# A two-block convolution and FFN kernel: the convolution's taps made by transfers inside SBUF, and the order of work around them

## What was changed

The three tiles of the composed kernel are kept in windows 3, 7 and 11 of the taps. Six transfers from SBUF to SBUF for each half fill the other windows, each moving rows by 32, 64 or 96 up or down; VectorE writes zeros into the parts that none of them reaches, at the start. The tensor in DRAM, its zeros, the store and the loads are gone. As the second block's composed kernel now lands where the first block's taps are read, its step (1,4) and the copy behind it are put after the first two groups of the first block's convolution, and the order of the network's stages and the convolution's groups is written anew. The second block's transfers are issued as soon as its kernel is kept.

```diff
-        h = sb("h", [P, 7, TOK])
+        h = sb("h", [P, 4, TOK])
...
         taps = sb("taps", [P, WINDOWS, TOK])
+        h3 = taps[:, J - 1::J, :]
...
-                    dve.wait_ge(S.kernel_out[hh], 16)
+                    dve.wait_ge(S.taps_in[hh], TAPS_IN)
...
-        def store_kernel(sp, L, hh):
+        def shift_taps(sp, L, hh):
+
             half = slice(hh * HN, (hh + 1) * HN)
+            sp.wait_ge(taps_zeroed, 3)
             sp.wait_ge(sems[L].kept, len(STEPS) - 1 + hh)
-            sp.dma_start(kernel_rows[L][ZERO_ROWS:KERNEL_ROWS, half].rearrange("(k p) t -> p k t", p=P),
-                         h3[:, :, half]).then_inc(sems[L].kernel_out[hh], 16)
-
-        def load_taps(sp, L, g):
-
-            if g % 2 == 0:
-                sp.wait_ge(sems[L].kernel_out[g // 2], 16)
-            windows = bass.AP(tensor=kernel_rows[L].tensor, offset=g * P,
-                              ap=[[TOK, P], [CH * TOK, WINDOWS], [1, P]])
-            sp.dma_start(taps[:, :, g * P:(g + 1) * P], windows).then_inc(sems[L].taps_in[g], 16)
+            for by in SHIFTS:
+                n = WINDOWS // J - (by < 0)
+                to, at = (CH * by, 0) if by > 0 else (0, -CH * by)
+                m = P - CH * abs(by)
+                first = J - 1 - by
+                sp.dma_start(taps[to:to + m, first:first + J * (n - 1) + 1:J, half], h3[at:at + m, 0:n, half]
+                             ).then_inc(sems[L].taps_in[hh], 16)
...
-                pe.wait_ge(X.taps_in[g], 16)
+                pe.wait_ge(X.taps_in[g // 2], TAPS_IN)
...
                 step(pe, 1, 3)
+                pe.wait_ge(N.kept, 3)
+                convolve(pe, 0, 0)
+                net_products(pe, 0, 3)
+
+                pe.wait_ge(N.kept, 4)
+                convolve(pe, 0, 1, range(0, 2))
+                net_products(pe, 0, 4)
+                convolve(pe, 0, 1, range(2, GB))
                 step(pe, 1, 4)
                 step_end(pe, 1, 4)
-                net_products(pe, 0, 3)
-                convolve(pe, 0, 0)
-                net_products(pe, 0, 4)
-
-                pe.wait_ge(N.kept, 4)
-                convolve(pe, 0, 1, range(0, 2))
                 net_products(pe, 0, 5)
-                convolve(pe, 0, 1, range(2, GB))
...
+                for w in range(J - 1):
+                    V.memset(taps[0:P - CH * (w + 1), w, :], 0.0).then_inc(taps_zeroed, 1)
...
                 keep(dve, 1, 3)
-                keep(dve, 1, 4)
                 net_values(dve, 0, link, 3)
                 net_values(dve, 0, link, 4)
+                keep(dve, 1, 4)
                 rows_low_parts(dve, 0)
```

More of the change, by code:

```diff
@@ L77 @@
 ALL = BLOCKS * LAYERS
-ZERO_ROWS = (J - 1) * CH
-KERNEL_ROWS = ZERO_ROWS + 3 * P
+SHIFTS = (1, 2, 3, -1, -2, -3)
 PAIRS = ALL // 2
@@ L127, in __init__ @@
         self.kept = sem("kept")
-        self.zeros_out = sem("zeros_out")
-        self.kernel_out = [sem(f"kernel_out{hh}") for hh in range(2)]
-        self.taps_in = [sem(f"taps_in{g}") for g in range(SUBS)]
+        self.taps_in = [sem(f"taps_in{hh}") for hh in range(2)]
         self.x_in = [sem(f"x_in{part}") for part in range(3)]
@@ L206, in build @@
         group_tables = top.enter_context(nc.semaphore("group_tables"))
+        taps_zeroed = top.enter_context(nc.semaphore("taps_zeroed"))
         lift2_padded = top.enter_context(nc.semaphore("lift2_padded"))
@@ L210, in build @@
         x1_rows = nc.dram_tensor("x1_rows", [TB, CH, J, NBLK], F32, kind="Internal").ap()
-        kernel_rows = [nc.dram_tensor(f"kernel_rows_{L}", [KERNEL_ROWS, TOK], F32, kind="Internal").ap()
-                       for L in range(BLOCKS)]
         const = sb("const", [P, CONST_COLS])
@@ L254, in build @@
         bd = sb("bd", [P, LAYERS * KT, P])
-        h = sb("h", [P, 7, TOK])
+        h = sb("h", [P, 4, TOK])
         seeds = (h[:, 0, :], second_seed[:])
         r0, h1b = [t[0:KT * CH] for t in seeds], [t[KT * CH:P] for t in seeds]
-        h1a, h2a, h2b, h3 = h[:, 1, :], h[:, 2, :], h[:, 3, :], h[:, 4:7, :]
+        h1a, h2a, h2b = h[:, 1, :], h[:, 2, :], h[:, 3, :]
         taps = sb("taps", [P, WINDOWS, TOK])
+        h3 = taps[:, J - 1::J, :]
         xin = sb("xin", [P, TB, NBLK + 2])
@@ L562, in keep @@
             last.then_inc(X.kept, 1)
-        def store_kernel(sp, L, hh):
+        def shift_taps(sp, L, hh):
             half = slice(hh * HN, (hh + 1) * HN)
+            sp.wait_ge(taps_zeroed, 3)
             sp.wait_ge(sems[L].kept, len(STEPS) - 1 + hh)
-            sp.dma_start(kernel_rows[L][ZERO_ROWS:KERNEL_ROWS, half].rearrange("(k p) t -> p k t", p=P),
-                         h3[:, :, half]).then_inc(sems[L].kernel_out[hh], 16)
-        def load_taps(sp, L, g):
-            if g % 2 == 0:
-                sp.wait_ge(sems[L].kernel_out[g // 2], 16)
-            windows = bass.AP(tensor=kernel_rows[L].tensor, offset=g * P,
-                              ap=[[TOK, P], [CH * TOK, WINDOWS], [1, P]])
-            sp.dma_start(taps[:, :, g * P:(g + 1) * P], windows).then_inc(sems[L].taps_in[g], 16)
+            for by in SHIFTS:
[5 more added lines that the diff above has]
+                             ).then_inc(sems[L].taps_in[hh], 16)
+        TAPS_IN = 16 * len(SHIFTS)
         edge_sems = [EdgeSems(top, nc, L) for L in range(BLOCKS)]
@@ L865, in _ @@
                 sp.dma_start(lifts[1][:], d["lifts"][1]).then_inc(N.lift_in, 16)
-                sp.wait_ge(zeroed, 3)
+                sp.dma_start(xin[:, :, 0:NBLK], d["xc"]).then_inc(S.x_in[0], 16)
                 for L in range(BLOCKS):
[L868 to L879, removed]
+                    for hh in range(2):
+                        shift_taps(sp, L, hh)
                 sp.dma_start(up_raw, d["up"]).then_inc(N.up_in, 16)
@@ L886, in _ @@
                 sp.dma_start(bd[:], d["bd"][1]).then_inc(N.net_in, 16)
[L887 to L890, removed]
                 def store_x1(s):
```

## The computation

```python
# four layers: same, upsample with blur, same, blur with downsample
out = x
for i, typ in enumerate(TYPES):
    out = _layer(out, style, weights[i], biases[i], mod_w[i], mod_b[i], typ)
...
x = x + ffn0(cond0(x))      # silu(gate) * up, then down; inner width 1376 (two halves)
x = x + ffn1(cond1(x))      # channels permuted, 16 heads of up, gelu, down, permuted back
```

## The kernel as it stood

| what | value |
|---|---|
| time, median of 3 | 203.66 us |
| the profiled execution | 204.02 us |
| its span on the slowest core (5) | 202.2 us |
| spans of the 8 cores | 197.9 to 202.2 us |
| TensorE busy on the slowest core | 189.0 us, 93% |
| VectorE, ScalarE, GpSimd busy | 89.6, 57.3, 73.3 us |
| taps<-kernel_rows | 8 transfers of 768 KB, median 14.4 us to landing |
| kernel_rows<-h (composed kernel) | 4 transfers of 384 KB, median 4.2 us to landing |
| kernel_rows<-h (zeros) | 2 transfers of 192 KB |
| first to last start of the matmuls on taps | 45.0 to 169.3 us |

### Profiler output for the unedited kernel

One profiled execution on the slowest core, in us unless ns is written; L12 is line 12 of the kernel. 1 busy time (PEld: TensorE's weight loads), 2 busy tenths in 40 slices (PEclk: granted clock), 3 DMA queues, 4 the chain that ended last, 5 costly groups with the idle time before them and its releaser, 6 DMA issues.

```text
span 202.2 us, 2532 instructions; the slowest of 8 cores (197.9 to 202.2 us)
## 1 busy us (share of the span) xinstructions
PE 189.0 (93%) x972; PEld 145.4 (72%) x972; DVE 89.6 (44%) x195; ACT 57.3 (28%) x97; POOL 73.3 (36%) x71
## 2 busy tenths in 40 slices
PE   6969990799999999999999999999999999999993
PEld 6927560679887888888888888877889997646452
DVE  0786589843552333032730321431523647754224
ACT  7104460000531431236212331004000045465630
POOL 3185899200000446754967519992000000000000
PEclk9996999579999999999999999999999999999999
DMA  4999963993496899999702000000144210000005
GB/s 115 252 303 295 297 231 91 259 281 115 135 277 160 213 222 276 253 300 253 233 10 106 0 0 0 3 0 0 54 134 123 69 41 0 3 0 0 0 3 207
DMA packets 22940, 26.86 MB, mean 133 GB/s; under 512 B 1392, under 2 KB 17520, under 8 KB 22544
## 3 DMA queue, kind: packets, MB, share of 16 engines
q1 hardware_dynamic: 19792, 18.24, 32.1%
q10 hardware_dynamic: 3136, 8.46, 13.7%
HBM read 22.63 MB, written 4.06 MB: 132 GB/s over the span
## 4 chain that ended last, share of the span: by engine, by line
PE 86%; DVE 9%; issue 2%; DMA 2%; ACT 1%; DVEq 0%
PE bank L842 15%; PE bank L843 15%; PE bank L844 15%; PE bank L770 9%; PE bank L1092 5%; PE bank L1135 4%; DVE net_two L676 3%; PE bank L598 3%; PE bank L511 2%; PE bank L1105 2%; PE bank L512 2%; PE bank L1122 2%; DMA style<-in_style 2%; PE bank L1108 2%; DVE rows L747 1%
## 5 line engine op out<-in xcount | busy, mean ns | idle before, releaser
L838 POOL TENSOR_TENSOR u_lo<-raw,u_hi 128x1024 fp32r<-128x1024 f32 (+1 forms) x11 | 26.3, 2390 | 50.5 <-ACT d_hi L832 50.5
L842 PE MATMUL bank<-z_hi,u_hi 128*128 128x512 f32 (+1 forms) x84 | 33.3, 396 | 0.0
L843 PE MATMUL bank<-z_lo,u_hi 128*128 128x512 f32 (+1 forms) x84 | 33.3, 396 | 0.0
L844 PE MATMUL bank<-z_hi,u_lo 128*128 128x512 f32 (+1 forms) x84 | 33.3, 396 | 0.0
L1295 DVE TENSOR_TENSOR hid<-hid,bank 128x512 f32<-128x512 f32 (+1 forms) x11 | 7.6, 688 | 55.7 <-PE bank L844 55.7
L770 PE MATMUL bank<-taps,xin 128*126 128x128 f32 (+1 forms) x192 | 23.6, 277 | 0.0
L770 PEld LDWEIGHTS bank<-taps,xin 128*126 128x126 f32 (+1 forms) x192 | 22.1, 190 | 1.5 <-issue 1.5
L832 ACT ACTIVATE u_hi<-raw 128x1024 fp32r<-128x1024 f32 (+1 forms) x11 | 11.5, 1041 | 25.3 <-PE bank L844 12.7
L844 PEld LDWEIGHTS bank<-z_hi,u_lo 128*128 128x128 f32 (+1 forms) x84 | 15.6, 186 | 4.1
L843 PEld LDWEIGHTS bank<-z_lo,u_hi 128*128 128x128 f32 (+1 forms) x84 | 15.6, 186 | 4.0
L842 PEld LDWEIGHTS bank<-z_hi,u_hi 128*128 128x128 f32 (+1 forms) x84 | 15.6, 185 | 4.0
(11 more groups left out here) (155 smaller groups left out, 287.1 us busy)
## 6 DMA issues: line engine op xcount, KB each, us to landing
taps<-kernel_rows SPq DMA_DIRECT2D x8, 768.0 KB, 14.4
raw<-in_gu ACTq DMA_DIRECT2D x10, 512.0 KB, 7.6
raw<-in_dn ACTq DMA_DIRECT2D x10, 256.0 KB, 8.7
bd<-in_bd SPq DMA_DIRECT2D x2, 768.0 KB, 11.9
kernel_rows<-h SPq DMA_DIRECT2D x4, 384.0 KB, 4.2
res<-in_xr SPq DMA_DIRECT2D x1, 1024.0 KB, 9.9
xin<-in_xc SPq DMA_DIRECT2D x1, 1024.0 KB, 15.1
h<-in_up SPq DMA_DIRECT2D x1, 1024.0 KB, 7.9
```

What stands on the lines that cost most here:

```text
L838: last = G.tensor_tensor(low, src, high.bitcast(F32), ALU.subtract)
L842: MM(dst, a_hi, b_hi, start=first, stop=False)
L843: MM(dst, a_hi, b_lo, start=False, stop=False)
L844: return MM(dst, a_lo, b_hi, start=False, stop=final)
```

## A guess before measuring

TensorE was taken to bound the kernel, busy 93% of the span. The edge product's wait of about 1.4 us and stage 4's 0.3 us gave 1.7 us at most; less overlaps, 203.66 + 1.4 = 205.1 us, range 202.9 to 206.5.

## Measured

Slower: a run takes 2.3% more time than it did.

The changed kernel takes 208.71 us (median), 203.66 us before, on the same chip; the ratio of the comparable executions is 1.0232, with a 95% interval of 1.0208 to 1.0257. It is slower, by 5.05 us where 1.4 us was forecast. One execution of each kernel, at 221.12 and 220.47 us, was disturbed (the changed kernel's had two cores at a granted clock of 0.84 and 0.85) and is left out here, as is one of the kernel before at 225.41 us further on.

The account below looks back on a forecast made before the run.

Parts of the forecast that it names:

- TensorE bounds this kernel, and the taps are not on the path: Whole span, slowest core: TensorE busy 93%; first block's convolution starts at 45.0 us without waiting for taps, so earlier taps gain nothing.
- The price of the new order: First block's edge network: later edge product and stage 4 add 1.7 us at most, 1.4 us after small overlaps.
- The wait for the edge rows: Before the first edge product: only the third group's 24 matmuls cover the edge-row copies, so it waits about 1.4 us.
- Nothing in it moves the 6.1 us wait: Before the first block's convolution: TensorE's 6.1 us wait for a VectorE operation of the edge network stays unchanged.
- The rival named in the prediction: Edge network: VectorE's long operation slips between GpSimd's, earlier taps let the convolution follow at once; about 201.5 us, chance of faster 0.19.

## Afterwards

### Why the prediction was wrong

**The main cause.** The kernel is slow (208.71 us against 203.66) because, in each of the four executions that count, one to four of the eight cores lose some 5 us, and the time is that of the slowest core. What they lose it to, in the execution that has a trace, is a collision of VectorE with GpSimd between 23 and 35 us. VectorE's two small operations that scale the ends of the sequences take 11.5 us, not 0.3 to 0.4. They begin after GpSimd has started the operation that leads into its run of low parts (on the slowest core 23.52 after 23.26 us; the low parts are what is left of the weights when their rounded part is taken off) and are not let through before the run is over. When GpSimd was made to wait for those two operations, and nothing else was changed, the kernel took 204.43 us, 0.3% above the kernel before, where without that wait it was 2.3% above. The transfers inside SBUF, the overwritten taps and the new order all stay in that kernel.

**"TensorE bounds this kernel, and the taps are not on the path": right for the slowest core.** The convolution did not wait for taps there before, and the faster transfers (4.1 us to landing, 14.4 before) brought nothing there. On cores where VectorE gets in early they do matter: with the order alone changed and the taps still over DRAM, the convolution of those five cores stood idle for 1.7 to 4.6 us (put down to "issue"), and they ended at 196.4 to 202.7 us; with the transfers inside SBUF such cores stood idle there for 0.4 us at most and ended at 195.0 to 196.6 us. In the trace of the changed kernel no core is such a core, and even one core held back would set the time, so none of this reaches it.

**The price of the new order, 1.4 us: right in mechanism, close in size.** The prediction said that the edge product would wait because only a third group of matmuls stands between the flip and it, and that stage 4 would wait 0.3 us. The trace shows 1.1 us, of which every core had 0.2 us before, and 0.3 us. (The wait for the edge rows alone was put at 1.4 us.) That is 1.2 us by the waits, and 1.0 us by the time when the order alone was changed.

**"Nothing in it moves the 6.1 us wait": the step that failed.** That wait is TensorE's for VectorE's operation at the edge network's second stage, which GpSimd's run of low parts holds up. The prediction took the run as given and missed that dropping the two stores of zeros, 192 KB each, moves what leads into it. In the traces of the two kernels the second block's factors are worked on from 16.1 us, not 17.1, and GpSimd's run starts about 1 us earlier. (Part of this may be the scatter of single executions: with the stores in place and only the order changed, the two times were 16.7 and 24.2 us, against 17.1 and 24.6 before.) ScalarE's high part of the first piece, which GpSimd waits for, ends at 23.2 us and not at 25.1. That has these effects:

- On the cores without a collision the run ends earlier. The wait at the network's second stage is 4.7 us on the mean of seven cores, 5.8 us on the mean of the seven cores before that had it. This gives back about 1 us of the order's price, and is why those cores are where they were (200.4 to 202.4 us).
- It takes away the lead that VectorE had for its two operations at the ends of the sequences: 2.1 us on the mean of the cores before, 0.9 us at the least; 0.65 us after, and less than nothing on one core. The prediction did not look at those operations, as they took 0.3 us and nobody waited for them.
- It takes away GpSimd's pause for the first piece. In the three traces without stores of zeros VectorE's second-stage operation got in early on 1 of 24 cores, in the five traces with them on 19 of 40. A late start alone is not a collision: with the order alone changed, VectorE also began 0.26 us after the diagonal on one core, GpSimd then paused for 0.62 us, and the two operations took 0.95 us.

**The rival named in the prediction**, with a time of about 201.5 us, was this same race of VectorE with GpSimd, but only for the good case, in which VectorE slips in and the time falls. The bad case, in which an earlier operation is caught, was not given a chance. With eight cores and the slowest one counting, the bad case has eight tickets in each execution, and one is enough; the good case would have needed all eight. That case does exist: with the two stores moved behind the load of the input, and nothing else changed, one execution in five had all eight cores at 195.1 to 197.0 us and took 198.83 us.

**How firmly the earlier links are known.** That the collision costs the 2% is shown by the added wait. It was seen in two traces (the changed kernel, and that kernel with the memsets on GpSimd); in the executions without a trace it is inferred from cores at 204.8 us or more. That the missing stores bring it on is shown in part. With the two stores put back, for nothing to read, it came in 5 of 12 executions, and with VectorE's memsets moved away as well in 4 of 10, where the changed kernel had it in all 4. With the memsets moved alone it came in 4 of 4, so these are not a cause. What keeps the rate at 4 in 10 with the stores back, against 2 in 32 for the kernel before, stays open. The placing of the buffers in SBUF, which the change also shifts, was not tried. VectorE's own start, 23.0 us where it was 22.5, is a difference between two single executions; in the traces of the other six kernels it lies between 22.4 and 23.0 us, in no order that follows the change, so it is not put down to it. That the pause of GpSimd decides who gets in is read from the traces; no run was made to test it.

The Trainium skill's page "SBUF — State Buffer" (section "Who interferes with whom") has the rule behind the collision: a VectorE instruction with two inputs in SBUF contends with a GpSimd instruction that reads SBUF, and one with at most one such input, outside its 2-port modes, does not. The traces agree: the two operations caught here read both inputs from SBUF. VectorE's copies out of PSUM, 0.42 us each, ran beside GpSimd's low parts with no delay.

### What to carry to other kernels

Before a transfer is taken out of a crowded queue, ask what lands earlier for it, and which engine then starts earlier, also where that engine is off the path. Look on every core for pairs of VectorE and GpSimd operations that miss each other by a microsecond or less (here 0.87 us at the least before the change): the trace shows them as harmless, and in a kernel timed by the slowest of eight cores one hit in eight sets the time. Where such an order matters, one semaphore wait can fix it: here it held GpSimd for 0.8 us, off the path, and took the kernel from 208.7 to 204.4 us. A transfer that nobody waits for can also be what makes another engine pause, and the pause can be worth something.

### What the hardware showed that I had not expected

VectorE was locked out not for one GpSimd operation but for a whole run of them. On the slowest core of the changed kernel six low parts followed each other without a gap from 24.26 to 34.87 us, with a diagonal ahead of them, and a VectorE operation of 0.2 us did not get in at any of the borders. In other traces VectorE did get in at a border: with the stores moved behind the load of the input, on one core its operation started at 29.93 us, took 0.88 us, and the border was at 30.66 us.

What goes with the one or the other can be read from the eight traces, 64 cores in all. On 20 cores VectorE got in at the network's second stage before the six low parts were over. On each of them GpSimd had had to wait for one of the first three pieces: it began that piece less than 0.1 us after ScalarE had ended its high part, and on 19 of the 20 this was the first piece, 3 to 7 us before VectorE came. On the other 44 cores every piece had been ready for 0.24 us or more, and VectorE was held until the run was over. So a run that GpSimd entered without a pause stayed closed, and one that it entered after a pause stood open at its borders. Why that is so the traces do not show. Cores on which VectorE got in ended at 194.8 to 199.0 us, but for two at 201.8 and 202.7 us in the kernel with the order alone changed; the others ended at 199.3 to 203.2 us, and the two with a collision at 205.4 and 206.9 us.

Half clock lasts: on that slowest core TensorE had no matmul from 27.6 to 35.1 us, the granted clock was 1.00 until 30 us, 0.74 in the next 2 us and then 0.50 until 44 us, although TensorE was busy throughout from 36 us on. On another core of the same execution, with 4.3 us without a matmul, it was 0.50 from 34 to 40 us.
